# Eighteen expert tiles moved in beside the last attention steps of a decoder layer

## What was changed

The two functions become one. The tokens of the first two batches get rows, sums and records in DRAM of their own; their counts make 18 full tiles known early. Steps 38 to 48 each run four groups of an early tile between the parts of the attention; seven more early tiles follow beside the last records, then 54 late tiles. Down products follow their up group by two groups, not by a tile. The sums of the early tokens are copied over before the late adds. In all steps the second residual goes from POOL to VectorE. From step 38 on, POOL takes the inverse deviations and ScalarE the gelus ahead of their other work. The last eight expert weight pieces come earlier.

```diff
-PIECE_STEPS = [2, 3, 4, 5, 6, 7, 8, 9, 12, 16, 20, 24, 28, 32, 36, 40]
+PIECE_STEPS = [2, 3, 4, 5, 6, 7, 8, 9, 12, 15, 18, 21, 24, 28, 32, 36]
+EARLY = 18
+EARLY_BATCHES = 2
+EARLY_TILES = TB * EARLY_BATCHES
+COUNT_STEP = HALF_STEPS[1] + (TB + 1) * (EARLY_BATCHES - 1) + 2
+MIX0 = PIECE_STEPS[-1] + 2
+GROUPS_PER_STEP = HC // GRP
+MIXED = STEPS - MIX0
+LAG = 2
+HALF_RING = 4
+H_RING = 2
+def up_bank(i):
+    return 0 if i < MIXED_GROUPS else (i - MIXED_GROUPS) % 3
...
 # SyncE
+                if s == record_step(EARLY_BATCHES) - 1:
...
+                    for e in range(EXP):
+                        at = slice(e * CAP, e * CAP + EARLY_BATCHES * N)
+                        sp.dma_start(slots1[at, :], slots[at, :]).then_inc(records_copied, 16)
+                if s == MIX0 - 2:
+                    for t in range(4):
+                        records(t)
+                if s >= MIX0 - 1:
+                    turned_rows(s - MIX0 + 1)
+                    if s - MIX0 + 5 < EARLY:
+                        records(s - MIX0 + 5)
+            for t in range(MIXED + 1, ETILES):
+                if t == EARLY:
+                    for u in range(EARLY, EARLY + 4):
+                        records(u)
+                turned_rows(t)
+                if t == EARLY + 2:
+                    for u in (EARLY - 2, EARLY - 1):
+                        sp.wait_ge(y_added[u % 2], moved(u))
+                    for g in range(EARLY_TILES):
+                        sp.dma_start(acc_out[g], acc1_out[g]).then_inc(sums_copied, 16)
...
 # POOL, in each step
                 if c4 is not None:
                     inverse_deviation(2, c4)
+                if s >= MIX0:
+                    gather(s - MIX0 + 2)
                 if c0 is not None:
                     inverse_deviation(0, c0)
                 if c1 is not None:
                     inverse_deviation(1, c1)
                 for b, half, t in sends:
                     scatter(b, half, t * TOPK, 2)
-                if c3 is not None:
-                    second_residual(c3)
                 if chain_tile(s + 1, 1) is not None:
                     residual_bias(chain_tile(s + 1, 1))
+                if s > MIX0:
+                    result(s - MIX0 - 1)
                 for b, half, t in sends:
                     scatter(b, half, t * TOPK + 2, 2)
...
 # ScalarE
+            for s in range(MIX0, STEPS):
+                i = GROUPS_PER_STEP * (s - MIX0)
+                gelu(i)
+                # copies of z and q, exp of the logits of c3, shares, copy of x1
+                gelu(i + 1)
+                # copy of x2, high rows, copies of the probabilities
+                if t >= 1:
+                    results(t - 1)
+                gelu(i + 2)
+                gelu(i + 3)
...
 # VectorE
+                if s == MIX0 - 2:
+                    early_slots()          # 16 small instructions, each waits for the last
+                if s == MIX0 - 1:
+                    factors()
+                    early_scales()         # 11 more
+            for s in range(MIX0, STEPS):
+                # moments 2
+                halves(i - 1)
+                # norm 2
+                halves(i)
+                # heads, moments 0, gates, first sum, moments 1
+                halves(i + 1)
+                # router logits, norms 0 and 1, low rows
+                halves(i + 2)
+                # logit maximum and shift of c2, value rows of c3, routing, second_sum of c3
+            for i in range(MIXED_GROUPS - 1, NGROUPS):
+                halves(i)
+                # the 36 small instructions of the late tables, behind four of these
...
 # TensorE
+            for s in range(MIX0, STEPS):
+                up_products(i)
+                # turn z and q
+                down_products(i - LAG)
+                # turn x1, heads
+                up_products(i + 1)
+                # turn x2, projection
+                down_products(i + 1 - LAG)
+                # router, turn the probabilities
+                up_products(i + 2)
+                # context logits
+                down_products(i + 2 - LAG)
+                # context values
+                up_products(i + 3)
+                down_products(i + 3 - LAG)
+                positions(s)
+            for i in range(MIXED_GROUPS, NGROUPS):
+                up_products(i)
+                down_products(i - LAG)
```

More of the change, by code:

```diff
@@ L36 @@
 NG = HC // GRP
-UBANKS = 4
 TRASH = SB * P
@@ L113, in record_sends, with record_step, rows_moved @@
     return []
+def record_step(b):
+    return HALF_STEPS[0] + 2 + (TB + 1) * b
+def rows_moved(g):
+    return sum(32 if u < EARLY_TILES else 16 for u in range(g % 2, g + 1, 2))
 def bank_uses():
@@ L151, in bank_uses @@
             use(sm, "out", c0)
+        if s >= MIX0 and c4 is not None:
+            use(tr, "x2", c4)
         if c1 is not None:
             use(sm, "wo", c1)
+        if s >= MIX0 and c4 is not None:
+            use(sm, "rt", c4)
         if c3 is not None:
@@ L162, in bank_uses @@
             use(sm, "pv", c3)
-        if c4 is not None:
+        if s < MIX0 and c4 is not None:
             use(tr, "x2", c4)
@@ L172, in bank_uses @@
                 use(sm, "pos", b, half)
+        if s == COUNT_STEP:
+            use(sm, "early")
     use(sm, "cnt")
@@ L178, with big_places, parts, size @@
 BIG_ORDER = list(BIG)
+def big_places():
+    place, held, before = {}, {}, {}
+    for key in BIG_ORDER:
+        mixed = key[0] == "lg" and key[1] >= MIXED_TILE
+        place[key] = 0 if mixed else BIG[key] % 2
+        before[key] = held.get(place[key])
+        held[place[key]] = key
+    return place, before, held
+MIXED_TILE = chain_tile(MIX0, 2)
+BIG_PLACE, BIG_BEFORE, BIG_LAST = big_places()
+def parts(t):
+    return SB if t < FULL else 1
+def size(t):
+    return P * parts(t)
+def parts_to(t):
+    return sum(parts(u) for u in range(t + 1))
+def moved(t):
+    return 16 * sum(parts(u) for u in range(t % 2, t + 1, 2))
+def chunks(t):
+    return 512 // size(t)
+GROUP = [(t, g) for t in range(ETILES) for g in range(HC // chunks(t))]
+NGROUPS = len(GROUP)
+def last_group(t):
+    return sum(HC // chunks(u) for u in range(t + 1)) - 1
+MIXED_GROUPS = MIXED * GROUPS_PER_STEP
+assert GROUPS_PER_STEP == last_group(0) + 1
+def up_bank(i):
+    return 0 if i < MIXED_GROUPS else (i - MIXED_GROUPS) % 3
+def up_bank_before(i):
+    return max((u for u in range(max(0, i - 4), i) if up_bank(u) == up_bank(i)), default=None)
+def sum_bank(t):
+    return 0 if t < MIXED else (t - MIXED) % 2
+def sum_bank_before(t):
+    return max((u for u in range(max(0, t - 3), t) if sum_bank(u) == sum_bank(t)), default=None)
 def layer_kernel(nc, x, ctx, mask, Wq, bq, Wk, bk, Wv, bv, Wo, bo, ln_g, ln_b, xb, router, up, down, out):
@@ new lines, in layer @@
+        hh = place("hh", [P, HALF_RING, GRP * SLOTS], F16)
+        hl = place("hl", [P, HALF_RING, GRP * SLOTS], F16)
+        place("rest_of_V", [P, TB * CC * (P + 1) - 2 * HALF_RING * GRP * SLOTS // 2])
+        sums = place("sums", [P, NT, C])
+        fstat = place("fstat", [P, 2, 6])
+        fmv = place("fmv", [P, NT, 2])
+        fvar = place("fvar", [P, NT])
+        frstd = place("frstd", [P, NT])
+        fprod = place("fprod", [P, NT])
+        fshift = place("fshift", [P, NT])
+        carved[0], spare[0] = 0, y[:, :, :, :].rearrange("p a b c -> p (a b c)")
@@ new lines, in layer @@
+        xg_loaded = [sem(f"xg_loaded{i}") for i in range(2)]
+        y_added = [sem(f"y_added{i}") for i in range(2)]
+        xt_loaded = [sem(f"xt_loaded{i}") for i in range(2)]
+        up_ready, gelu_ready = sem("up_ready"), sem("gelu_ready")
+        hh_ready, hl_ready, down_ready, y_ready = sem("hh_ready"), sem("hl_ready"), sem("down_ready"), sem("y_ready")
+        gate_ready = sem("gate_ready")
+        G = 4
+        GROUPS = NT // G
+        BY_DVE = 1
+        sums_loaded = [sem(f"sums_loaded{g}") for g in range(GROUPS)]
@@ L448, in _ @@
                     clear_memory()
-                for n in range(2 * EXP):
+                for n in range(2 * EXP - 1):
                     if s == max(PIECE_STEPS[n] - 1, 0 if n < 2 else PIECE_STEPS[n - 2] + 2):
@@ new lines, in _ @@
+            for i in range(MIXED_GROUPS, NGROUPS):
+                gelu(i)
+                t, _ = GROUP[i - LAG]
+                if i - LAG == last_group(t):
+                    results(t)
+            results(ETILES - 1)
+            for g in range(GROUPS):
+                act.wait_ge(fshift_ready, g + 1)
+                for i in range(g * G + BY_DVE, (g + 1) * G):
+                    act.activation(sums[:, i, :], sums[:, i, :], ACT.Identity, scale=frstd[:, i:i + 1], bias=fshift[:, i:i + 1]).then_inc(normed_s, 1)
@@ L883, in tile_tables @@
[L883 to L888 removed]
+                                         in1=wp[:, :, 1], op0=ALU.mult, op1=ALU.mult).then_inc(factor_step, 1)
@@ new lines, in factors, with early_scales, done @@
+                dve.wait_ge(factor_step, 1)
```

(203 more changed lines are left out.)

867 lines of the change are left out of this document (422 added, 445 removed).

## The computation

```python
# x (4, 1024, 256), ctx (4, 77, 512); attention with 16 heads of 16, cross attention with 8 heads of 32
x = layernorm(x + linear_attention(x))             # softmax(q) over 16, softmax(k) over the tokens
x = layernorm(x + cross_attention(ctx, x, mask))   # 77 keys
def ffn(x):                                        # 8 experts, 4 of them per token, hidden 1024
    routing_weights = jax.nn.softmax(jnp.einsum('bsd,de->bse', x, router_w), axis=-1)
    topk_weights, topk_indices = jax.lax.top_k(routing_weights, 4)
    topk_weights = topk_weights / jnp.sum(topk_weights, axis=-1, keepdims=True)
    h = gelu(jnp.einsum('bsd,edh->bseh', x, up_w))
    expert_outputs = jnp.einsum('bseh,ehd->bsed', h, down_w)
    gathered = jnp.take_along_axis(expert_outputs, topk_indices[:, :, :, None], axis=2)
    return jnp.sum(topk_weights[:, :, :, None] * gathered, axis=2)
x = layernorm(x + ffn(x))
```

## The kernel as it stood

| | |
|---|---|
| time, median of 3 | 1320.84 us |
| profiled execution: its time, its span | 1324.88 us, 1322.8 us |
| mean granted TensorE clock | 0.903 |
| busy: PE, PEld, DVE, ACT, POOL | 1128.0, 926.8, 745.1, 477.4, 659.7 us |
| chain that ended last: PE, of it `psu` and `psy` | 55%, 28% and 27% of the span |

### One profiled run, no edit

How to read it: one execution, slowest core, us unless ns; L and a number is a source line. 1 busy time by engine, 2 the same in 40 slices (tenths; PEclk the granted TensorE clock), 3 DMA queues, 4 the chain that set the end, 5 groups by cost and what they waited for, 6 DMA issues and landing times.

```text
span 1322.8 us, 26761 instructions
## 1 busy us (share of the span) xinstructions
PE 1128.0 (85%) x8570; PEld 926.8 (70%) x8570; DVE 745.1 (56%) x1803; ACT 477.4 (36%) x896; POOL 659.7 (50%) x769
## 2 busy tenths in 40 slices
PE   6569888888987772099999999999999999999970
PEld 3255665655665552088888888888888888888860
DVE  2667868777887774264444555444555444454325
ACT  3754434434533430033333333333333333333223
POOL 2023437737757776534445555445555444554424
PEclk9879978978977875599999999999999999999995
DMA  6431212222221110145444444454444445443426
GB/s 167 146 115 39 75 33 75 77 63 55 65 67 45 56 33 21 35 63 80 75 78 77 78 75 79 77 77 78 74 77 79 80 73 79 76 77 61 66 37 254
DMA packets 159965, 100.59 MB, mean 76 GB/s; under 512 B 106956, under 2 KB 151168, under 8 KB 159840
## 3 DMA queue, kind: packets, MB, share of 16 engines
q1 hardware_dynamic: 129824, 63.21, 19.4%
q0 software_dynamic: 30016, 35.68, 16.7%
HBM read 49.55 MB, written 31.59 MB: 61 GB/s over the span
## 4 chain that ended last, share of the span: by engine, by line
PE 55%; DMA 1%; DVE 1%; POOL 1%; issue 1%; SPq 0%; ACT 0%; ACTq 0%; POOLq 0%; DVEq 0%
PE psu L1321 28%; PE psy L1335 27%; POOL frstd L1298 1%; DMA token_sums<-y,rec 1%; DVE fstat L1419 1%; DMA sums<-token_sums 0%; DVE sums L1411 0%; DMA xT<-xg 0%; SPq L1239 0%; POOL fvar L1296 0%; SPq L1240 0%; DVE fmv L1422 0%; SPq L1247 0%; ACT sums L1378 0%; ACTq L1156 0%
## 5 line engine op out<-in xcount | busy, mean ns | idle before, releaser
L1321 PE MATMUL psu<-xT,w_up 128*128 128x256 f16 (+1 forms) x3456 | 379.8, 268 | 37.4 <-DMA xT<-xg 37.4
L1282 POOL DMA_INDIRECT token_sums<-y,rec x135 | 223.8, 1658 | 332.3 <-ACT y L1367 308.2
L1321 PEld LDWEIGHTS psu<-xT,w_up 128*128 x3456 | 326.5, 98 | 80.7 <-issue 38.7
L1335 PE MATMUL psy<-w_down,hh 128*128 x2160 | 357.7, 273 | 0.0
L1335 PE MATMUL psy<-w_down,hl 128*128 x1080 | 294.6, 273 | 0.0
L1359 ACT ACTIVATE h<-psu,up_scale 128x512 f32<-128x512 f32 x270 | 185.5, 687 | 179.8 <-PE psu L1321 133.8
L1335 PEld LDWEIGHTS psy<-w_down,hh 128*128 128x128 f16 x2160 | 211.2, 98 | 25.6
L1398 DVE SCALAR_TENSOR_TENSOR hl<-h,h_scale,hh 128x512 f16<-128x512 f32 x270 | 202.9, 752 | 9.6
L1396 DVE TENSOR_SCALAR hh<-h,h_scale 128x512 f16<-128x512 f32 x270 | 132.6, 491 | 90.8 <-ACT h L1359 81.3
L1386 DVE TENSOR_SCALAR gate<-rec,y_scale 128x2 f32<-128x2 f32 (+1 forms) x72 | 16.3, 227 | 292.8 <-ACT y L1367 279.3
L1367 ACT ACTIVATE y<-psy,gate 128x256 f32<-128x256 f32 x135 | 57.0, 470 | 312.0 <-PE psy L1335 312.0
(11 more groups left out here) (213 smaller groups left out, 1288.6 us busy)
## 6 DMA issues: line engine op xcount, KB each, us to landing
w_down<-in_L_ffn_up_w_dram SPq DMA_DIRECT2D x8, 1024.0 KB, 5.1
w_down<-in_L_ffn_down_w_dram SPq DMA_DIRECT2D x7, 1024.0 KB, 5.7
XA<-in_x_dram SPq DMA_DIRECT2D x32, 128.0 KB
XRES<-in_x_dram SPq DMA_DIRECT2D x32, 128.0 KB
token_sums<-X SPq DMA_DIRECT2D x32, 128.0 KB
token_rows<-XR SPq DMA_DIRECT2D x32, 128.0 KB
sums<-token_sums SPq DMA_DIRECT2D x8, 512.0 KB, 6.9
out_dram<-sums SPq DMA_DIRECT2D x8, 512.0 KB, 2.6
```

Source lines behind the costliest of these rows:

```text
L1282: pool.indirect_dma_start(acc, bass.IndirectOffsetOnAxis(ap=rec[:, t % RING, j, 0:1], axis=0), y[:, t % 2, j, :], None, compute_op=ALU.add ...
L1321: ins = pe.matmul(psu[use % UBANKS][:, i * size(t):(i + 1) * size(t)], w[:, ws, c, m:m + P], xT[:, t % 2, xs * CC + c, 0:size(t)], start=( ...
L1335: ins = pe.matmul(ytile(t)[:, j, :], (hh, hl)[hs][:, t % 2, c, j * P:(j + 1) * P], w[:, ws, c, :], start=(n == 0), stop=(n == 3 * HC - 1))
```

## On the chip

The edit saved 4.7% of the run time.

The changed kernel takes 1259.77 us (median of 4 runs, 1257.99 to 1261.24) against 1320.99 us before: ratio 0.9534, 95% interval 0.9523 to 0.9545, or 61 us less. The profiled execution took 1257.99 us, with a span of 1256.1 us and a mean granted TensorE clock of 0.939.

The account below looks back on a forecast made before the run. Bound first by latency, then by TensorE. Of 260 us taken over, 187 us of mixed steps plus 10, 10 and 5 us for tables and copied sums make 212 us; 1321 - 48 = 1273 us, range 1250 to 1303 us.

Parts of the forecast that it names:

- 260 us are taken over: From step 38 to the first expert product 145 us, plus eleven tiles worth 115 us leaving the expert stage.
- 19 us for a full mixed step: Steps with an expert tile inside attention: TensorE needs 18 us with the tile, 19 us with some in-order waits.
- 133 us for seven: Seven full mixed steps, before the attention chain runs out, cost 133 us in all.
- 7.7 us of attention: Attention's TensorE work per mixed step, from 15 to 16 of 20 us busy, at a clock of 0.83.
- 10.4 us of tile: Expert stage: a full tile of 96 products costs TensorE 10.4 us, from 4603 products in 500 us.
- The waits for which a microsecond was added: Full mixed steps: some in-order waits lift TensorE's 18 us with the tile to 19 us.
- 54 us for the four light steps: Last four mixed steps, where the attention chain runs out: 16, 14, 13 and 11 us.
- 10 us for early tables ahead of step 38: Ahead of the mixed steps: 10 us added for building the early tables.
- 10 us for the late tables: Late tables between the halves: 10 us added.
- 5 us for the copied sums: Adds that wait for the copied sums: 5 us added.
- The danger named: Mixed steps become round trips, 27 us full, 18 us light: stretch 261 us, kernel 1347 us; slower had chance 0.06.

## Looking back

### Why the prediction was right in the mechanism and short on the gain

The forecast was 1273 us, a gain of 48 us, in a range of 1250 to 1303 us. The measured time is 1259.77 us, a gain of 61 us; by the two traces it is 66.7 us, as the profiled execution of the kernel before was slower than its median and that of the changed kernel the fastest of its four.

The main cause, shown by taking each part away: expert work fills TensorE in two places where it had stood still. Inside the attention steps 38 to 48, which take eleven of the eighteen early tiles, that is worth 33 us (with the early tiles run behind the steps instead of inside, the ratio to the kernel before rose from 0.9534 to 0.9784). Beside the last records and tables it is worth 30 us (with eleven early tiles only, and none for that gap, the ratio was 0.9761, and TensorE stood still for 35.2 us).

Only about half of the 33 us is idle time. In steps 38 to 48 of the kernel before TensorE was busy 71.2 of 107.4 us and stood still for 36 us. In the changed kernel it stands still for 9.6 us ahead of these steps and for 10.5 of their 176.9 us, 16 us less. The other half is that the attention products take less time, by an estimate from the busy times of the two traces. TensorE is busy 166.4 us in the mixed steps. Eleven tiles of 10.4 us, less the two groups of down products that follow behind the last step, are about 112 us of it. That leaves 54 us for the attention where it took 71 us, 17 us less.

Point by point:

- The forecast that 260 us are taken over was right: 107 us of steps, 37.4 us of gap, and 11 tiles of 10.4 us left the expert stage. The 61 tiles behind the steps take 615 us where 724 - 115 = 609 us were expected, 6 us more.
- The forecast of 19 us for a full mixed step and 133 us for seven was too much, and is the largest miss. They took 114 us (423.0 to 537.3 us), 16.3 us each. The step that failed is the sum of 7.7 us of attention, 10.4 us of tile and some waits. The 7.7 us were read at a mean clock of 0.83. With the tile beside it TensorE is busy 43.94 of 44 us, the granted clock is 1.00, and the same attention products fit into 16.5 - 10.4 = 6.1 us: four projection products take 1.03 us there, and 1.91 us at the lower clock ahead of the mixed steps. The clock is not all of it. In a step of the kernel before that ran wholly at 1.00 (435.09 to 443.81 us) TensorE was busy 6.61 us, so about 1.1 us of the 1.6 us is the clock. That the other 0.5 us comes from groups no longer standing alone is not shown by a run. The waits for which a microsecond was added did not occur in steady steps. The Trainium skill ("TensorE: Matmul & The Clock Gate", Part 1) describes a gate that passes half of the clock pulses while the array has been idle and all of them once it is busy. The granted levels agree, 0.50 from 500 to 560 us of the kernel before and 1.00 in the mixed steps; 1.91 to 1.03 us is a little less than a factor of two.
- The forecast of 54 us for the four light steps (16, 14, 13 and 11 us) was too little; they took 62.6 us (16.0, 16.5, 18.6 and 11.6 us). In the two in the middle TensorE waited 3.15 and 4.85 us for the second norm. Ahead of each of these norms POOL had sent eight records, and with two gathers and two adds that was 17.0 us of transfers in a row (542.1 to 559.1 us). With these writes spread over four steps the kernel came to a ratio of 0.9485 and the steps ended 7.2 us earlier. The forecast counted POOL's time on average over the full steps, not at its peak.
- The 10 us for early tables ahead of step 38 were right, TensorE waited 9.6 us for the first turned rows. The 10 us for the late tables were too much: TensorE waited 4.9 us for the halves that stand behind them, and no run tested what hides the rest. The 5 us for the copied sums did not come: TensorE shows no wait for them.
- The danger named was that every mixed step becomes a round trip, at 27 us for a full one. It did not come, but it was real and is held off by one thing. With POOL's gathers and record writes ahead of its inverse deviations, the mixed steps took 210.2 instead of 176.9 us, and the kernel came to a ratio of 0.9826, 39 us above the changed kernel. That uses up the whole worth of the mixing. ScalarE's order alone is worth 1.0 us in the mixed steps (177.9 us), and its ratio of 0.9566 cannot be told from 0.9534 with certainty.

So the sum has three misses: 19 us too much for the full steps, 9 us too little for the light ones, and 9 to 10 us too much for late tables and copies. The second hides a part of the others, which is luck. Together they leave the gain 13 us short by the measured times and 19 us by the traces.

### What to carry to other kernels

Where a stage that is bound by latency stands ahead of one that is bound by TensorE, moving tiles of the second into the first pays twice: the idle time is filled, and the work that was there before takes less time, for the most part as it runs at the full clock (here 16 us of idle time, and about 17 us by the estimate above). So price its products by rows at the full clock and not at the mean one. Before mixing, lay out the queue of the engine that issues the transfers, step by step and not on average: a small instruction on which the norm depends must stand ahead of the transfers, and record writes should be spread so that no step has twice its share (worth 6 us here). A gap behind a stage (last records, tables) wants work of its own whose inputs are ready much earlier.

### What the runs showed of the hardware

- An indirect transfer holds POOL for 0.95 to 1.26 us as a record write and in nearly all cases as a gather, and for 1.5 to 2.0 us as an adding one, and between two of them POOL begins nothing for 0.30 us. A record write moves 2 KB and a gather 128 KB by the kernel's shapes, and both hold it equally long, so here the bytes did not set this time. With POOL's transfers ahead of the inverse deviation (0.26 and 0.57 us), six of them made TensorE wait 3.1 us and ten of them 9.4 us. The Trainium skill ("DMA: Bandwidth & Descriptors", SWDGE vs HWDGE vs iDMA) says that for such transfers the cores of GpSimd compute the descriptors in software. The busy POOL rows fit that, though they do not show what the engine does in them.
- A late norm can cost more than its wait. With both orders undone, a wait of 3.13 us in a mixed step was followed by products at the lower clock: four projection products took 1.91 us behind it and 1.03 us in the changed kernel, and over 438 to 482 us TensorE was granted 0.93 instead of 1.00. It need not happen: the changed kernel's wait of 3.15 us lies in a stretch (553 to 571 us) granted 1.00.
- Executions of the same instructions ahead of step 38 differed by up to 9 us, with count products of 356 ns in a late one and 252 ns in an early one, and with 331.7 us of busy TensorE at a clock of 0.86 against 322.4 us at 0.88. A comparison of two traces should start at the stretch that the edit touches.
